# Ring lengths in the values and logits stages of a graph network, and one addition moved from GpSimd to VectorE

### Which function is being tuned?

```python
h = relu(layernorm(x))                                # 50000 nodes, 64 channels
x = x + L0(h, edges, edge_attr_16)                    # two GATv2 blocks, 4 heads, 25000 edges and a loop on each node
#   per block: h = relu(graph_norm(h))
#     logits = att . leaky_relu(Wl h[src] + Wr h[dst] + We ea)
#     alpha  = softmax of the logits over the edges of one dst
#     out    = mean over heads of segment_sum(Wl h[src] * alpha, dst) + bias
h = relu(layernorm(x))
x = x + L1(h, edges, edge_attr_64)                    # edge MLP, segment mean, node MLP
```

### Which lines change?

Four numbers or places differ. The rings of `gat_logits` have 7 buffers instead of 4, those of `gat_values` 6 instead of 3, and the gathered sources 16 chunks of buffers instead of 28. In `dense_final` GpSimd no longer adds the table of changes (`DY`) to the first block's table (`T0`); VectorE adds `T0` to the sum and then `DY` to the sum, in two instructions, and the semaphore `joined` now counts the first of these.

```diff
-AHEAD = 28
+AHEAD = 16
...
 def gat_logits(nc, block, held, a, m, b, table, fill):
-    RING = 4
+    RING = 7
...
 def gat_values(nc, block, held, m, b, table):
-    RING = 3
+    RING = 6
...
         @block.gpsimd
         def _(pool):
-            def join(s):
-                (p, t), k = shape(s), s % 2
-                pool.wait_ge(loaded[k], 64 * (s // 2 + 1))
-                nc.gpsimd.tensor_tensor(T0[k][0:p, 0:t, :], T0[k][0:p, 0:t, :], DY[k][0:p, 0:t, :], ALU.add).then_inc(joined, 1)
-
...
-            join(0)
             for s in range(STEPS):
-                if s + 1 < STEPS:
-                    join(s + 1)
                 centre(s)
...
             def add(s):
                 (p, t), k = shape(s), s % 2
+                dve.wait_ge(loaded[k], 64 * (s // 2 + 1))
+                x = X[k][0:p, 0:t, :]
+                nc.vector.tensor_tensor(x, x, T0[k][0:p, 0:t, :], ALU.add).then_inc(joined, 1)
                 dve.wait_ge(joined, s + 1)
-                x = X[k][0:p, 0:t, :]
-                nc.vector.tensor_tensor(x, x, T0[k][0:p, 0:t, :], ALU.add).then_inc(added, 1)
+                nc.vector.tensor_tensor(x, x, DY[k][0:p, 0:t, :], ALU.add).then_inc(added, 1)
                 dve.wait_ge(added, s + 1)
```

### What did one profiled run look like?

How to read it: one execution, slowest core, us unless ns; L and a number is a source line. 1 busy time by engine, 2 the same in 40 slices (tenths; PEclk the granted TensorE clock), 3 DMA queues, 4 the chain that set the end, 5 groups by cost and what they waited for, 6 DMA issues and landing times. The chain is left out here.

```text
span 3282.8 us, 25521 instructions
## 1 busy us (share of the span) xinstructions
PE 1873.7 (57%) x6368; PEld 952.5 (29%) x6368; DVE 1308.1 (40%) x1680; ACT 816.9 (25%) x1214; POOL 1557.1 (47%) x1491
## 2 busy tenths in 40 slices
PE   2247986627777654666555457734443553332986
PEld 2246332202222233111111112214441212332655
DVE  8643432153333334222222365526772112332456
ACT  3224653300000002443444200002221222110444
POOL 7677777604444447741000037754336775776000
PEclk8569998758887857777777779866666665555988
DMA  5546322312222233211001134437762221011538
GB/s 212 157 158 215 89 77 61 50 48 79 82 85 84 86 116 115 55 47 37 33 33 33 36 97 134 133 120 282 299 257 75 51 52 28 29 33 32 201 139 278
DMA packets 163440, 347.24 MB, mean 106 GB/s; under 512 B 48369, under 2 KB 80185, under 8 KB 163217
## 3 DMA queue, kind: packets, MB, share of 16 engines
q1 hardware_dynamic: 94670, 210.10, 19.1%
q10 hardware_dynamic: 21970, 83.44, 7.0%
q0 software_dynamic: 46704, 52.62, 6.9%
HBM read 239.15 MB, written 112.69 MB: 107 GB/s over the span
## 5 line engine op out<-in xcount | busy, mean ns | idle before, releaser
L906 POOL DMA_INDIRECT edge_channels<-table_x,gidx x400 | 381.3, 953 | 139.8 <-issue 137.7
L1023 PE MATMUL bank<-edge_channels,wself 128*128 128x512 f32 x400 | 302.5, 900 | 223.4 <-ACT edge_channels L1073 219.5
L1409 POOL DMA_INDIRECT table_dy<-gv_out,sidx x200 | 196.5, 983 | 488.1 <-DVE gv_out L1362 428.5
L1409 POOL DMA_INDIRECT table_x<-gv_out,sidx x200 | 196.5, 982 | 342.2 <-ACT gv_out L1392 291.1
L1308 PE MATMUL bank<-gv_weighted,wout 128*64 128x512 f32 x400 | 247.0, 750 | 183.2 <-DVE gv_weighted L1347 183.1
L927 POOL DMA_INDIRECT gs_rows<-table_x,gidx x200 | 193.6, 968 | 128.5 <-issue 59.7
L1347 DVE TENSOR_TENSOR gv_weighted<-bank,gv_alpha 128x1024 f32<-128x1024 f32 x100 | 121.9, 1219 | 306.3 <-issue 238.7
L1409 POOL DMA_INDIRECT table_mean<-em_out,sidx x200 | 201.4, 1007 | 88.1 <-issue 61.7
L1636 POOL DMA_INDIRECT eh_gathered<-table_h,gidx x200 | 188.7, 944 | 71.1 <-issue 62.3
L1123 DVE TENSOR_TENSOR_SCAN gl_spread<-gl_goes_back,gl_spread,edge_channels 64x512 f32<-64x512 bf16 x49 | 62.9, 1283 | 380.1 <-DMA gl_goes_back<-goes_back_row 380.0
L1031 PE MATMUL bank<-gl_difference,wedge 80*128 80x512 f32 x400 | 199.0, 620 | 0.0
(11 more groups left out here) (242 smaller groups left out, 3509.6 us busy)
## 6 DMA issues: line engine op xcount, KB each, us to landing
gv_alpha<-alpha_row SPq DMA_DIRECT2D x400, 128.0 KB, 2.8
h_sum<-in_x SPq DMA_DIRECT2D x13, 960.0 KB, 4.7
table_x<-h_out ACTq DMA_DIRECT2D x13, 960.0 KB, 3.7
gb_rows<-table_x ACTq DMA_DIRECT2D x13, 960.0 KB
table_x<-gb_next ACTq DMA_DIRECT2D x13, 960.0 KB, 8.6
ts_rows<-table_x ACTq DMA_DIRECT2D x13, 960.0 KB, 4.7
df_second<-table_x SPq DMA_DIRECT2D x13, 960.0 KB
df_first<-table_x SPq DMA_DIRECT2D x13, 960.0 KB
```

What stands on the lines that cost most here:

```text
L906: pool.indirect_dma_start(m["HT"][:, at:at + C], None, m["T"][0][:, :], bass.IndirectOffsetOnAxis(ap=m["gidx"][:, t, side:side + 1], axis= ...
L1023: nc.tensor.matmul(z_bank[i % 2][f][:, :], m["wself"][:, f * P:(f + 1) * P], chunk(i), start=True, stop=False, skip_group_check=True).then ...
L1409: pool.indirect_dma_start(table[:, :], bass.IndirectOffsetOnAxis(ap=m["sidx"][:, t:t + 1], axis=0), OE[k][:, j, :], None, bounds_check=N - ...
```

### What were the times without the change?

| | before |
|---|---|
| median of 3 runs | 3280.52 us (3279.30 to 3289.38) |
| profiled execution: its time / its span | 3284.52 us / 3282.8 us |
| TensorE busy | 1873.7 us (57%) |
| VectorE busy | 1308.1 us (40%) |
| GpSimd busy | 1557.1 us (47%) |
| ScalarE busy | 816.9 us (25%) |
| mean granted TensorE clock | 0.745 of full speed |

### Faster or slower?

Faster: a run takes 14.8% less time than it did.

| | before | after |
|---|---|---|
| median of 4 runs | 3279.91 us (3279.03 to 3289.38) | 2796.95 us (2796.51 to 2798.69) |
| profiled execution's span | 3282.8 us | 2795.2 us |
| TensorE busy | 1873.7 us | 1682.2 us |
| VectorE busy | 1308.1 us | 1342.1 us |
| GpSimd busy | 1557.1 us | 1508.6 us |

The ratio is 0.8523, with a 95% interval of 0.8507 to 0.8539: 483 us less. Most of it went from two stages. In the first values stage, from the first load of alpha to the start of the last scatter, the time fell from 1182.8 - 727.3 = 455.5 us to 998.8 - 723.4 = 275.4 us, 180 us less. In the second logits stage, from the first load of the flags to the start of the last subtraction, it fell from 1855.9 - 1274.1 = 581.8 us to 1372.0 - 1090.5 = 281.5 us, 300 us less. The two make 480 of the 483 us.

What follows compares the result with a forecast made beforehand. Late loads were taken to bound the first values and second logits stages, with mainly TensorE's work remaining. 3280.5 - 115 - 236 + 6 for the dense pass's additions gave 2935.5 us; predicted 2935 us, range 2875 to 3015.

Steps and rivals of the forecast that it cites:

- The first values stage: Six buffers end the wait of each load for the marking of chunk c-3; 6.6 us a chunk, 115 us less.
- GpSimd's scatters at 5.3 us a chunk: First values stage: pace of GpSimd's scatters, taken from the second values stage, remaining beside TensorE's 6.5 us a chunk.
- The second logits stage: Seven buffers hide the backward scan's 380.1 us wait for its load; 350 instead of 586 us, 236 us less.
- the price of TensorE's work: Second logits stage: TensorE needs 7.2 us a chunk, about 6.2 at clock 0.90; 7.0 us a chunk expected.
- The first logits stage: It has no backward scan waiting for a late load, so its time stays.
- The second values stage: It already runs at GpSimd's pace and gains nothing.
- Sixteen gather buffers: 16 instead of 28 should suffice, since a gather of four tiles is quicker than a chunk of logits.
- The last dense pass: VectorE gets 28 us more work, but is busy only 190.29 of 273 us; most hides behind loads.
- the 6 us charged: Last dense pass: the part of VectorE's 28 us of additions expected to show in the time.
- The way to the other side: Both stages' waits only pass to another partner, and all 28 us of adds show: 3308 us; chance of slower 0.02.

### Why the prediction named the right mechanisms and too small a gain

The prediction said 2935 us, with a range of 2875 to 3015; the kernel takes 2796.95. Point by point:

**The first values stage: the mechanism was right, the size was off.** The prediction said that a chunk's load is issued only after the marking of the chunk three back, so that load and use alternate, and that more buffers take the wait away. That is the cause: with the longer values rings alone the kernel took 3103.28 us instead of 3287.09. The failed term is what remains, put at 6.6 us a chunk and a gain of 115 us. TensorE's work was taken for 6.5 us a chunk; it takes 4.96, busy 30.00 us of 30 at a granted clock of 1.00, the level of 2.4 GHz. The other term that the prediction named, GpSimd's scatters at 5.3 us a chunk, was nearly right and sets the stage's length now: 257.6/50 = 5.15 us a chunk without a pause. The stage gained 180 us, and 445 - 50 x 5.3 = 180 is what the prediction's own sum gives without the wrong price of TensorE.

**The second logits stage: the same.** The prediction said that the backward scan waits for a load issued too late, 380.1 us in all, and that this wait goes. It is 1.6 us now, and with the longer logits rings and 16 gather buffers alone the kernel took 2973.02 us instead of 3276.83. The failed term is again the price of TensorE's work, 7.0 us a chunk and 236 us of gain: TensorE is busy for 255.97/50 = 5.1 us a chunk, and the stage takes 281.5/50 = 5.6 us a chunk and gained 300 us. What makes up the half microsecond between the two was not tried.

**The step that failed is one: TensorE's busy time under waits was taken for the price of its work.** The prediction divided TensorE's busy time by 50 chunks, 6.5 and 7.2 us, brought only the second down for the clock, to 6.2 us at 0.90, and then put the stages at 6.6 and 7.0 without saying what makes up the difference. The busy time of the slow stages holds matmuls that ran at 1.2 GHz behind a wait, so when the waits go, the price goes down with them. Even scaling by the mean clock comes out too high: 326.02 x 0.81/50 = 5.3 and 358.73 x 0.78/50 = 5.6 us, where 251.18 x 0.95/50 = 4.8 and 255.97 x 0.97/50 = 5.0 were measured. The mean clock is over time, while the slow matmuls lie at the start of each burst. Two groups of the second logits stage before show it, the matmul that follows the wait and the one that ends the burst (mean ns behind the busy time):

```profile
L1023 PE MATMUL bank<-edge_channels,wself 128*128 128x512 f32 x200 | 180.6, 1057 | 223.3 <-ACT edge_channels L1073 219.5 <-DVE gl_apart L1141 3.7
...
L1031 PE MATMUL bank<-gl_difference,wedge 80*128 80x512 f32 x200 | 99.9, 622 | 0.0
```

And the same two after:

```profile
L1023 PE MATMUL bank<-edge_channels,wself 128*128 128x512 f32 x200 | 101.3, 630 | 25.9 <-DVE gl_apart L1141 21.9 <-ACT edge_channels L1073 3.8
L1031 PE MATMUL bank<-gl_difference,wedge 80*128 80x512 f32 x200 | 99.2, 619 | 0.0
```

Both have 512 columns. The one behind the wait took 1057 ns and takes 630; the one at the end of the burst took 622 and takes 619. Two windows of the kernel before cut one such burst in two, the first part at a granted clock of 0.51 and the second at 1.00, the levels of 1.2 and 2.4 GHz:

```profile
1612.93:1616.57 3.64, 3.64 (x4) 1.14 (x5) 1.14 (x2) 1.49 (x2) 0.00 (x0) 0.51 0.00 0
1616.57:1619.80 3.23, 3.19 (x13) 1.11 (x12) 0.00 (x0) 1.37 (x2) 0.00 (x0) 1.00 0.02 6
```

The price without waits stood in the old trace, in the 622 ns of the matmul that ends the burst. For the first values stage it stood there too, in one whole chunk that ran at full clock, with the 16 records of a chunk in 5.02 us:

```profile
887.04:892.06 5.02, 5.02 (x16) 1.92 (x16) 1.82 (x2) 0.38 (x1) 2.08 (x3) 1.00 0.26 77
```

That the clock followed the waits, and not the waits the clock, was tested in the first values stage of the kernel before: with much of TensorE's waits filled by unused matmuls the clock there rose from 0.81 to 0.98, the matmuls of the weighted rows shortened from 809 to 633 ns, and the time did not move (ratio 1.0005, 0.9995 to 1.0016). For the second logits stage this was not tried. There TensorE's matmuls stand inside the loop that ends with the load (subtraction, logits, their store, the next load, the scan), so a filled TensorE could have shortened that turn; how much of the 300 us the clock alone is worth there stays open.

**The first logits stage: right.** It was said to stay as it is, having no backward scan: from its first to its last subtraction it takes 347.5 us (316.9 to 664.4), where it took 349.2 (319.1 to 668.3).

**The second values stage: right.** It was said to run at GpSimd's pace and to gain nothing: its scatters start over 257.5 us before (1932.0 to 2189.5) and 257.6 us after.

**Sixteen gather buffers: right.** With them, VectorE's additions and the old rings the ratio was 0.9998 (0.9985 to 1.0011). GpSimd then waits 190.3 us for free buffers, and no stage gets longer by it. The reason given, that a chunk's gather is quicker than its logits, holds with little to spare in the whole change: the gathers start over 1279.4 - 1013.4 = 266.0 us, 5.3 us a chunk, and the stage takes 5.6.

**The last dense pass: right that it hides, the 6 us charged do not show.** VectorE adds 28.3 us of work in a stage of 269 us with a DMA share of 0.73. The pass took 266.1 us where it had taken 269.1, but over all the kernels run it took 261.9 to 275.2, so this pair shows neither a gain nor a cost. With VectorE's additions and the 16 gather buffers, but the old rings, the whole kernel's interval of 0.9985 to 1.0011 is -5 to +4 us for both parts together, which leaves no room for a net charge of 6.

**The way to the other side did not come.** It said that the waits pass to another partner and give nothing. They did pass to other partners, but in the first values stage GpSimd's 5.15 us and TensorE's 4.96 are little more than half of the old turn of 8.9 us.

The main cause, then, outright: in two stages each turn held a load from issue to landing, because the ring was one buffer too short. One more buffer in each ring gives all of the gain: with rings of 4 and 5 instead of 6 and 7 the kernel took 2799.86 us, ratio 0.8516 (0.8492 to 0.8540). The turn of the first values stage falls from 8.9 us to the next bound, the 5.15 us of GpSimd's scatters with 4.96 us of TensorE at full clock close below, and that of the second logits stage from 581.8/50 = 11.6 us to 5.6.

### What carries over to other kernels?

Where an engine waits for a load in every turn, write the loop down: which use frees the buffer, how long the load takes from there, which use needs it; one buffer more spreads that loop over two turns. Here that was enough: half of the old turns, about 4.5 and 5.8 us, came near or under what the other engines need, and the buffers after that gave nothing. Whether a longer loop would go on dividing with each buffer was not tried. Price the work that remains with the rows of matmuls that ran without a wait ahead of them, since the mean of a stage full of waits holds the low clock as well. When the ring needs room, look for a set of buffers that another engine fills so far ahead that no stage waits for it.

### What did the runs show of the hardware that was not expected?

A stage can be at a low mean clock and lose nothing by it, as the unused matmuls in the first values stage show: the stage took 455.5 us at a clock of 0.81 and 456.5 us at 0.98. And TensorE can take up work for free in such a stage: 140.8 us of extra matmuls went into waits that were there anyway. The Trainium skill, page "TensorE: Matmul & The Clock Gate", section "HAM oscillation — how this bites in real kernels", describes a kernel whose TensorE goes cold in every wait for a DMA; the rows of 1057 and 622 ns above agree.
